# Half of the first matrix in 512-byte pieces, transposed by VectorE in place of TensorE

## The chip, the cores and the metric

The kernel runs on one core of a Trainium2 chip. Its metric is the device time of one execution in microseconds (us). The core has five engines with queues of their own: TensorE (PE in the profile, its weight loads PEld), VectorE (DVE), ScalarE (ACT), GpSimd (POOL) and SyncE (SP), which here issues nearly all DMAs. They wait for each other and for the DMAs through semaphores.

## The reference

Sixteen matrices x of 512 by 512 are each multiplied from the left by a matrix T that an index picks out of 100, and added to the product. Index 0 would pick the last matrix.

```python
def reference(x, itok_B_1_98, L0_cond_T):
    ...
        Tb = T[fwd_steps - 1]
        return jnp.einsum('bij,bjk->bik', Tb, x)
    x = x + _L0_cond_ref(x, itok_B_1_98, L0_cond_T)
    return x
```

With x and T of type float32, out[b] = (T[itok[b] - 1] + I) x[b].

## The kernel before

A stage is the work on one of the 16 matrices. Its output is cut into four row blocks r = 0 to 3; block r holds the rows 4m + r, so that lane m of all four blocks holds four neighbouring rows. x lies in SBUF with rows 4p to 4p + 3 on lane p (c = 0 to 3 counts them). For a block r, TensorE needs T transposed: for each c a square of 128 by 128 with T's column 4p + c on lane p. These squares are the stationary operand, and x[c], 512 columns wide, streams past them into the PSUM bank acc_ps of the block.

Float32 is split into a rounded part and the rest, for both operands: ScalarE writes the rounded parts x_hi (L324) and Tt_hi (L329, L334), VectorE the rests x_lo (L401) and Tt_lo (L408). Each row block takes hi times hi, hi times lo and lo times hi for four values of c: 12 products of 512 columns (L240), 48 a stage, 768 in all. The identity matrix is added to T's own diagonal before the transposition, which gives the "x +" of the reference.

Matrices 1 to 15 come as 512-byte pieces: `load_T` issues four DMAs, one for each group of 32 lanes, each with 32 x 16 pieces of 128 numbers (L186). GpSimd adds the identity (L166), and VectorE transposes 32 by 32 blocks, one instruction for each row block (L390, from T_sb to Tt_sb). Tt_sb exists once, and each matrix overwrites it.

Matrix 0 is treated in another way: four DMAs bring natural rows of 2,048 bytes, one row block each (T_rows in the profile, L211). VectorE adds the identity to block 0 (L427), GpSimd to the others (L159), and TensorE transposes a block by four products with the identity matrix (L271) into a PSUM bank of slot 1, from which ScalarE and VectorE read it (L329, L408). The transposition of block r + 1 stands in TensorE's program between the products of block r that need Tt_hi and those that need Tt_lo.

The order of work is written out by hand for each engine, and each engine follows its own list. SP issues in this order: the indices, the four row blocks of matrix 0, four pieces of T of matrix 1, x of matrix 1, x and T of matrix 2, and then the loop. x of matrix 0 is issued by ScalarE. In ScalarE's list the wait for x of matrix 1 stands after the copy of result block 1 and ahead of the rounding of block 3 of matrix 0:

```python
            round_T0(2)
            take(0, 0, 1)
            act.wait_ge(x_loaded[1], MOVED)
            round_x(1, 0)
            round_T0(3)
```

Of the kernel before, what the change touches and what calls it, by code (L numbers as in the profile page):

```python
# [30 lines left out]
F32 = mybir.dt.float32  # L31
F32R = mybir.dt.float32r
P = 128

BLK = 32
G = P // BLK


def cond_resid_kernel(nc: bass.Bass, x: bass.AP, itok: bass.AP, T: bass.AP, out: bass.AP):
# [22 lines left out]

    out_rows = out.rearrange("b (m r) k -> b m r k", r=C)

    def lanes(g):
        return slice(g * BLK, (g + 1) * BLK)

# [4 lines left out]
    with ctx:  # L72
        def sb(name, shape, dt):
            return ctx.enter_context(nc.sbuf_tensor(name, shape, dt))

        def sem(name):
            return ctx.enter_context(nc.semaphore(name))
# [16 lines left out]
                  for s in range(SLOTS)]  # L94


        T0_rows = sb("T0_rows", [P, C, D], F32)
        itok_sb = sb("itok_sb", [1, B], itok.dtype)
        Tt0_ps = [acc_ps[1][r][:].rearrange("p (c m) -> p c m", c=C) for r in range(C)]

# [13 lines left out]

        mask_built = sem("mask_built")
        T_ready = sem("T_ready")
        Tt_ready = sem("Tt_ready")
        x_hi_ready = sem("x_hi_ready")
        x0_right_hi_ready = sem("x0_right_hi_ready")
# [10 lines left out]
        def own_diagonal(s):  # L130
# [3 lines left out]
            return bass.AP(tensor=whole.tensor, offset=whole.offset,  # L134
                           ap=[partitions, [D // BLK * column[0], P * BLK // D], [slot + column[0], D // BLK]])

        block = ctx.enter_context(nc.Block())

        @block.gpsimd
        def _(pool):  # L140
            nc.gpsimd.memset(identity[:], 0.0).then_inc(zeroed, 1)
            pool.wait_ge(zeroed, 1)
            nc.gpsimd.affine_select(out=identity[:], in_=identity[:], compare_op=ALU.not_equal, fill=1.0,  # L143
                                    base=0, pattern=[[-1, P]], channel_multiplier=1).then_inc(identity_ready, 1)
            nc.gpsimd.memset(diagonal_mask[:], 0.0).then_inc(mask_built, 1)
            pool.wait_ge(identity_ready, 1)

            for g in range(G):
                pool.wait_ge(mask_built, g + 1)
                nc.gpsimd.affine_select(out=diagonal_mask[:], in_=diagonal_mask[:], compare_op=ALU.not_equal,  # L150
                                        fill=1.0, base=-g * (BLK + P * BLK // D),
                                        pattern=[[-1, P * BLK // D], [0, D // BLK]],
                                        channel_multiplier=1).then_inc(mask_built, 1)

            pool.wait_ge(T0_ready, 1)
            for r in range(1, C):
                pool.wait_ge(T0_loaded[r], MOVED)
                own = T0_rows[:, r, r::C]
                nc.gpsimd.tensor_tensor(own, own, identity[:], ALU.add).then_inc(T0_ready, 1)  # L159
            pool.wait_ge(mask_built, G + 1)  # L160

            def add_identity(s, loads):

                pool.wait_ge(T_loaded[s], T_MOVED * loads)
                mask = diagonal_mask[:].rearrange("p (a s) -> p a s", s=D // BLK)
                nc.gpsimd.tensor_tensor(own_diagonal(s), own_diagonal(s), mask, ALU.add).then_inc(T_ready, 1)  # L166

            with pool.Fori(0, TURNS) as turn:
                for s in range(SLOTS):
                    add_identity(1 - s, turn + 1)  # L170
            add_identity(1, TURNS + 1)

        @block.sync
        def _(sp):
            def picked(b):

                t = sp.value_load(itok_sb[0:1, bass.ds(b, 1)], min_val=1 - K, max_val=K)  # L177
                return bass.ds((t + (K - 1)) % K, 1)

            def load_x(b, s):  # L180
                sp.dma_start(x_sb[s][:], x_rows[bass.ds(b, 1)].rearrange("o p c k -> (o p) c k")
                             ).then_inc(x_loaded[s], 16)

            def load_T(t, s):
                for g in range(G):
                    sp.dma_start(T_sb[s][lanes(g)], T_cols[t, g].rearrange("o a h n -> (o a) h n")  # L186
                                 ).then_inc(T_loaded[s], 16)

            def store(b, s):

                sp.wait_ge(y_ready, (b + 1) * C)
                sp.dma_start(out_rows[bass.ds(b, 1)].rearrange("o m r k -> (o m) r k"), y_sb[s][:]
                             ).then_inc(y_stored[s], 16)

            def reload(b, s, used_before=True):

                t = picked(b)

                sp.wait_ge(x_lo_ready, (b - 1) * HALVES)
                load_x(b, s)  # L200

                if used_before:
                    sp.wait_ge(Tt_ready, (b - 2) * C)
                load_T(t, s)


            sp.dma_start(itok_sb[:], itok.rearrange("(a n) -> a n", a=1)).then_inc(itok_loaded, 16)
            sp.wait_ge(itok_loaded, MOVED)
            t = picked(0)
            for r in range(C):  # L210
                sp.dma_start(T0_rows[:, r], T_rows[t, :, r].rearrange("o m j -> (o m) j")  # L211
                             ).then_inc(T0_loaded[r], 16)
            load_T(picked(1), 1)
            load_x(1, 1)
            reload(2, 0, used_before=False)
            with sp.Fori(0, RELOAD_TURNS) as turn:
                for s in range(SLOTS):
                    b = turn * SLOTS + s
                    reload(b + 3, 1 - s)
                    store(b, s)  # L220
            reload(B - 1, 1)
            store(B - 4, 0)
            store(B - 3, 1)
            store(B - 2, 0)

            for r in range(C - 1):
                sp.wait_ge(y_ready, (B - 1) * C + r + 1)
                sp.dma_start(out_rows[B - 1, :, r], y_sb[1][:, r]).then_inc(y_stored[1], 16)
            sp.wait_ge(last_left_ready, 1)
            sp.dma_start(out_rows[B - 1, :, C - 1, LEFT], y_sb[1][:, C - 1, LEFT]).then_inc(last_left_stored, 16)  # L230

            sp.wait_ge(y_stored[0], MOVED * B // SLOTS)
            sp.wait_ge(y_stored[1], MOVED * (B // SLOTS - 1 + C - 1))
            sp.wait_ge(last_left_stored, MOVED)
            sp.wait_ge(last_right_stored, MOVED)

        @block.tensor
        def _(pe):
# [35 lines left out]
            def first_stage():  # L274

                pe.wait_ge(Tt_hi_ready, 1)
                for half, ready in enumerate((x_hi_ready, x0_right_hi_ready)):
                    pe.wait_ge(ready, 1)
                    for c in range(half * HC, (half + 1) * HC):
                        product(0, 0, c, Tt_hi, x_hi, first=(c == 0))  # L280
                transpose_T0(1)
                pe.wait_ge(Tt_lo_ready, 1)
                for c in range(C):
                    product(0, 0, c, Tt_lo, x_hi)
                for half in range(HALVES):
                    pe.wait_ge(x_lo_ready, half + 1)
                    for c in range(half * HC, (half + 1) * HC):
                        last = product(0, 0, c, Tt_hi, x_lo, last=(c == C - 1))
                last.then_inc(multiplied, 1)
                for r in range(1, C):  # L290
                    pe.wait_ge(Tt_hi_ready, r + 1)
                    for c in range(C):
                        product(0, r, c, Tt_hi, x_hi, first=(c == 0))
                        product(0, r, c, Tt_hi, x_lo)
                    if r + 1 < C:
                        transpose_T0(r + 1)
                    pe.wait_ge(Tt_lo_ready, r + 1)
                    for c in range(C):
                        last = product(0, r, c, Tt_lo, x_hi, last=(c == C - 1))
                    last.then_inc(multiplied, 1)  # L300
# [20 lines left out]
        def _(act):  # L321
# [9 lines left out]
            def round_T(b, s, r):  # L331

                act.wait_ge(Tt_ready, (b - 1) * C + r + 1)
                nc.scalar.copy(Tt_hi[s][:, r], Tt_sb[:, r]).then_inc(Tt_hi_ready, 1)  # L334

            def take(b, s, r):

                act.wait_ge(multiplied, b * C + r + 1)
                nc.scalar.copy(y_sb[s][:, r], acc_ps[s][r][:]).then_inc(y_ready, 1)  # L339
# [16 lines left out]
            round_T0(0)  # L356
            round_T0(1)
            take(0, 0, 0)
            round_T0(2)
            take(0, 0, 1)  # L360
            act.wait_ge(x_loaded[1], MOVED)
            round_x(1, 0)
            round_T0(3)
            round_x(1, 1)
            round_T(1, 1, 0)
            take(0, 0, 2)
# [20 lines left out]
        def _(dve):  # L387
# [42 lines left out]
            rest_of_x(None, 0, 1)  # L430
            rest_of_T(0, 0, 1, from_sb=False)

            dve.wait_ge(T_ready, 1)
            transpose(1, 0)
            transpose(1, 1)
            rest_of_T(0, 0, 2, from_sb=False)
            transpose(1, 2)
            transpose(1, 3)
            rest_of_T(0, 0, 3, from_sb=False)
            rest_of_T(1, 1, 0)  # L440
            rest_of_x(1, 1, 0)
            rest_of_x(1, 1, 1)
# [31 lines left out]
```

## Time and profile before

| | |
|---|---|
| time of the runs, median (lowest to highest) | 191.03 us (190.83 to 191.06), 3 runs |
| time of the profiled execution | 191.01 us |
| its span, first to last instruction | 189.2 us |
| PE busy | 182.9 us, 97% of the span |
| PEld, DVE, ACT, POOL busy | 151.7, 139.5, 100.4, 14.2 us |
| products of line 240 | 256 x 94.9, 94.4 and 71.2 us busy |
| transpositions by PE (L271) | 16 of 128 columns, 3.0 us busy |
| transpositions by DVE (L390) | 60, 64.8 us, 1,109 ns each |
| DMA | 50.40 MB, mean 266 GB/s |

Matmuls overlap each other, so the pace of TensorE is read from the distance of their starts and not from their durations. Times in the rows are counted from the start of the span. A transfer's time "to landing" counts from the start of its issue. The profile's names leave the buffer number out: acc_ps is any of the eight banks.

### The profile page before, as it was taken

To read this page: it belongs to the slowest core of one execution; us is meant where nothing else is said; L and a number is where in the kernel's file an instruction comes from. 1 tells how busy PE (TensorE), PEld (TensorE's weight loads), DVE (VectorE), ACT (ScalarE), POOL (GpSimd) and SP (SyncE) were. 2 spreads that over 40 slices of the span, in tenths; PEclk is the share of its full clock that TensorE was granted. 3 is DMA by queue.
4 is the path that set the end of the run, shared out by engine and by line. 5 is a ranking of instruction groups with operands and counts; after the bars stand their busy time and mean duration, and the time that the engine had idled before them with its cause. 6 is when DMAs were issued, how large, how long until landed. Compare 5 with 4: busy or idle time off the path is not lost.

```text
span 189.2 us, 2701 instructions
## 1 busy us (share of the span) xinstructions
PE 182.9 (97%) x808; PEld 151.7 (80%) x808; DVE 139.5 (74%) x158; ACT 100.4 (53%) x161; POOL 14.2 (8%) x29
## 2 busy tenths in 40 slices
PE   6799999999999999999999999999999999999992
PEld 6688888888888888888888878888888888888881
DVE  0637989788686968679577796989779696987700
ACT  2325946482845538265282754658284554828421
POOL 4221020201010010100101001010100001010000
PEclk9999999999999999999999999999999999999998
DMA  5899979999999999999999999999999999962173
GB/s 208 286 234 404 201 232 232 402 209 378 225 326 285 231 374 163 361 223 241 349 178 355 236 292 319 237 369 208 395 219 335 285 308 305 265 257 87 52 281 111
DMA packets 37447, 50.40 MB, mean 266 GB/s; under 512 B 1602, under 2 KB 32578, under 8 KB 33474
## 3 DMA queue, kind: packets, MB, share of 16 engines
q1 hardware_dynamic: 37154, 49.16, 97.6%
q10 hardware_dynamic: 288, 1.18, 1.8%
q8 instruction: 2, 0.03, 0.1%
q14 instruction: 3, 0.02, 0.0%
HBM read 33.55 MB, written 16.78 MB: 266 GB/s over the span
## 4 chain that ended last, share of the span: by engine, by line
PE 94%; DMA 2%; SPq 0%; ACT 0%; issue 0%; DVE 0%; DVEq 0%
PE acc_ps L240 92%; DMA T_rows<-in_L_cond_T_dram 2%; PE acc_ps L271 1%; DMA itok_sb<-in_itok_B_dram 1%; PE acc_ps L304 1%; SPq L177 0%; DVE T_rows L427 0%; ACT y_sb L380 0%; ACT y_sb L381 0%; SPq L211 0%; DVEq L425 0%
## 5 line engine op out<-in xcount | busy, mean ns | idle before, releaser
L240 PE MATMUL acc_ps<-x_hi,Tt_hi 128*128 128x512 f32 x256 | 94.9, 392 | 0.0
L240 PE MATMUL acc_ps<-x_lo,Tt_hi 128*128 128x512 f32 x256 | 94.4, 390 | 0.0
L390 DVE STREAM_TRANSPOSE Tt_sb<-T_sb 128x512 f32<-128x512 f32 x60 | 64.8, 1109 | 12.5 <-POOL T_sb L166 12.5
L240 PE MATMUL acc_ps<-x_hi,Tt_lo 128*128 128x512 f32 x256 | 71.2, 390 | 0.0
L240 PEld LDWEIGHTS acc_ps<-x_hi,Tt_hi 128*128 128x128 f32 x256 | 48.4, 190 | 10.3 <-ACT Tt_hi L329 0.4
L240 PEld LDWEIGHTS acc_ps<-x_lo,Tt_hi 128*128 128x128 f32 x256 | 47.9, 188 | 10.3 <-DVE x_lo L401 0.3
L240 PEld LDWEIGHTS acc_ps<-x_hi,Tt_lo 128*128 128x128 f32 x256 | 47.9, 188 | 9.8
L408 DVE TENSOR_TENSOR Tt_lo<-Tt_sb,Tt_hi 128x512 fp32r<-128x512 f32 x60 | 40.4, 677 | 18.9 <-ACT Tt_hi L334 17.1
L334 ACT CAST Tt_hi<-Tt_sb 128x512 fp32r<-128x512 f32 x60 | 37.1, 620 | 32.4 <-DVE Tt_sb L390 32.4
L324 ACT CAST x_hi<-x_sb 128x1024 fp32r<-128x1024 f32 x31 | 32.6, 1052 | 38.9 <-DMA out_dram<-y_sb 35.5
L339 ACT COPY y_sb<-acc_ps 128x512 f32<-128x512 f32 x63 | 36.5, 582 | 5.2 <-PE acc_ps L240 5.1
L401 DVE TENSOR_TENSOR x_lo<-x_sb,x_hi 128x1024 fp32r<-128x1024 f32 x32 | 38.9, 1218 | 0.0
L166 POOL TENSOR_TENSOR T_sb<-T_sb,diagonal_mask 128x128 f32<-128x128 f32 x15 | 9.5, 632 | 148.0 <-DMA T_sb<-in_L_cond_T_dram 148.0
L304 PE MATMUL acc_ps<-identity 128*128 128x128 f32 x24 | 5.7, 427 | 1.5 <-POOL identity L143 1.5
L304 PEld LDWEIGHTS acc_ps<-identity 128*128 128x128 f32 x24 | 5.3, 331 | 1.5 <-POOL identity L143 1.5
L329 ACT CAST Tt_hi<-acc_ps 128x512 fp32r<-128x512 f32 x4 | 2.3, 586 | 6.3 <-PE acc_ps L271 6.3
L423 DVE CAST x_hi<-x_sb 128x1024 fp32r<-128x1024 f32 x1 | 0.7, 694 | 5.6 <-DMA x_sb<-in_x_dram 5.6
L271 PE MATMUL acc_ps<-identity,T_rows 128*128 128x128 f32 x16 | 3.0, 319 | 1.3 <-DVE T_rows L427 1.3
L408 DVE TENSOR_TENSOR Tt_lo<-acc_ps,Tt_hi 128x512 fp32r<-128x512 f32 x4 | 2.7, 666 | 2.0 <-ACT Tt_hi L329 2.0
L271 PEld LDWEIGHTS acc_ps<-identity,T_rows 128*128 128x128 f32 x16 | 2.6, 208 | 1.8 <-DVE T_rows L427 1.6
L159 POOL TENSOR_TENSOR T_rows<-T_rows,identity 128x128 f32<-128x128 f32 x3 | 2.5, 834 | 4.9 <-DMA T_rows<-in_L_cond_T_dram 4.8
L324 ACT ACT_TABLE_LOAD x1 | 1.3, 1283 | 1.1 <-PEq L463 1.1
(11 smaller groups left out, 3.6 us busy)
## 6 DMA issues: line engine op xcount, KB each, us to landing
T_sb<-in_L_cond_T_dram SPq DMA_DIRECT2D x60, 256.0 KB, 8.3
x_sb<-in_x_dram SPq DMA_DIRECT2D x15, 1024.0 KB, 8.9
out_dram<-y_sb SPq DMA_DIRECT2D x15, 1024.0 KB, 10.8
x_sb<-in_x_dram ACTq DMA_DIRECT2D x1, 1024.0 KB, 4.8
T_rows<-in_L_cond_T_dram SPq DMA_DIRECT2D x4, 256.0 KB, 3.9
out_dram<-y_sb SPq DMA_DIRECT2D x3, 256.0 KB, 3.5
out_dram<-y_sb SPq DMA_DIRECT2D x1, 128.0 KB, 2.1
out_dram<-y_sb ACTq DMA_DIRECT2D x1, 128.0 KB, 2.3
```

Of the source, the lines that this page charges most:

```text
L159: nc.gpsimd.tensor_tensor(own, own, identity[:], ALU.add).then_inc(T0_ready, 1)
L166: nc.gpsimd.tensor_tensor(own_diagonal(s), own_diagonal(s), mask, ALU.add).then_inc(T_ready, 1)
L240: return nc.tensor.matmul(acc_ps[s][r][:], T_part[s][:, r, c], x_part[s][:, c], start=first, stop=last)
L271: last = nc.tensor.transpose(Tt0_ps[r][:, c], T0_rows[:, r, c::C], identity[:])
L304: nc.tensor.matmul(acc_ps[1][C - 1][:, 0:P], identity[:], identity[:], start=True, stop=True)
L324: nc.scalar.copy(x_hi[s][:, cs], x_sb[s][:, cs]).then_inc(x_hi_ready, 1)
L329: nc.scalar.copy(Tt_hi[0][:, r], Tt0_ps[r]).then_inc(Tt_hi_ready, 1)
L334: nc.scalar.copy(Tt_hi[s][:, r], Tt_sb[:, r]).then_inc(Tt_hi_ready, 1)
L339: nc.scalar.copy(y_sb[s][:, r], acc_ps[s][r][:]).then_inc(y_ready, 1)
L390: nc.vector.transpose(Tt_sb[:, r].rearrange("p c (a h) -> p h c a", a=BLK), T_sb[s][:, r::C].rearrange("p h (n c) -> p h c n", n=BLK)).the ...
L401: nc.vector.tensor_tensor(x_lo[s][:, cs], x_sb[s][:, cs], x_hi[s][:, cs].bitcast(F32), ALU.subtract).then_inc(x_lo_ready, 1)
L408: nc.vector.tensor_tensor(Tt_lo[s][:, r], whole, Tt_hi[s][:, r].bitcast(F32), ALU.subtract).then_inc(Tt_lo_ready, 1)
```

## The change

Row blocks 2 and 3 of matrix 0 no longer come as natural rows. Eight DMAs, one for each group of 32 lanes and each of the two row blocks, bring them as 32 x 4 pieces of 128 numbers (512 bytes) into a new tile T0_blocks. GpSimd waits for all eight and adds the identity to both blocks in one instruction. VectorE transposes them by two instructions of the shape that it uses for other matrices, into the places 2 and 3 of Tt_sb; ScalarE rounds them from there, and VectorE takes the rest from there. TensorE's transpositions of blocks 2 and 3 are gone. Since Tt_sb is shared, VectorE now waits for its rest of block 3 of matrix 0 before it transposes blocks 2 and 3 of matrix 1 into the same places.

```diff
+    T_blocks = T.rearrange("t (a u r) (g n) -> t g a u r n", a=BLK, r=C, g=G)
...
-        T0_rows = sb("T0_rows", [P, C, D], F32)
+        PE_ROWS = 2
+        T0_rows = sb("T0_rows", [P, PE_ROWS, D], F32)
+        T0_blocks = sb("T0_blocks", [P, C, C - PE_ROWS, C * BLK], F32)
...
+        def own_block_diagonal():
+
+            whole = T0_blocks[:]
+            partitions, (u, _), (v, _), (column, _) = whole.ap
+            return bass.AP(tensor=whole.tensor, offset=whole.offset + PE_ROWS * column,
+                           ap=[partitions, [D // BLK * column, P * BLK // D], [u + C * column, C],
+                               [v + column, C - PE_ROWS]])
...
             pool.wait_ge(T0_ready, 1)
-            for r in range(1, C):
+            for r in range(1, PE_ROWS):
                 pool.wait_ge(T0_loaded[r], MOVED)
                 own = T0_rows[:, r, r::C]
                 nc.gpsimd.tensor_tensor(own, own, identity[:], ALU.add).then_inc(T0_ready, 1)
             pool.wait_ge(mask_built, G + 1)
+            pool.wait_ge(T0_blocks_loaded, MOVED * G * (C - PE_ROWS))
+            own = own_block_diagonal()
+            mask = diagonal_mask[:].rearrange("p (a u r) -> p a u r", u=C, r=C)[:, :, :, PE_ROWS:]
+            nc.gpsimd.tensor_tensor(own, own, mask, ALU.add).then_inc(T0_blocks_ready, 1)
...
-            for r in range(C):
+            for r in range(PE_ROWS):
                 sp.dma_start(T0_rows[:, r], T_rows[t, :, r].rearrange("o m j -> (o m) j")
                              ).then_inc(T0_loaded[r], 16)
+            for g in range(G):
+                for v in range(C - PE_ROWS):
+                    sp.dma_start(T0_blocks[lanes(g), :, v],
+                                 T_blocks[t, g, :, :, PE_ROWS + v].rearrange("o a u n -> (o a) u n")
+                                 ).then_inc(T0_blocks_loaded, 16)
             load_T(picked(1), 1)
...
-                    if r + 1 < C:
+                    if r + 1 < PE_ROWS:
                         transpose_T0(r + 1)
...
+            def round_T0_block(r):
+
+                act.wait_ge(Tt0_sb_ready, r - PE_ROWS + 1)
+                nc.scalar.copy(Tt_hi[0][:, r], Tt_sb[:, r]).then_inc(Tt_hi_ready, 1)
+
...
-            round_T0(2)
+            round_T0_block(2)
             take(0, 0, 1)
             act.wait_ge(x_loaded[1], MOVED)
             round_x(1, 0)
-            round_T0(3)
+            round_T0_block(3)
...
+            dve.wait_ge(T0_blocks_ready, 1)
+            for r in range(PE_ROWS, C):
+                nc.vector.transpose(Tt_sb[:, r].rearrange("p c (a u) -> p u c a", a=BLK),
+                                    T0_blocks[:, :, r - PE_ROWS].rearrange("p u (n c) -> p u c n", n=BLK)
+                                    ).then_inc(Tt0_sb_ready, 1)
+            rest_of_T(0, 0, 2)
             dve.wait_ge(T_ready, 1)
             transpose(1, 0)
             transpose(1, 1)
-            rest_of_T(0, 0, 2, from_sb=False)
+            rest_of_T(0, 0, 3)
+            dve.wait_ge(Tt_lo_ready, 4)
             transpose(1, 2)
             transpose(1, 3)
-            rest_of_T(0, 0, 3, from_sb=False)
             rest_of_T(1, 1, 0)
```

SP's list before, from the row blocks of matrix 0 to x of matrix 1 (a DMA is shown as destination, source and shape; TENSOR_LOAD reads an index out of SBUF):

```order
L211 DMA T_rows<-in_L_cond_T_dram 128x512
L211 ISA
L211 DMA T_rows<-in_L_cond_T_dram 128x512
L177 TENSOR_LOAD itok_sb
L177 ISA x2
L186 ISA
L186 DMA T_sb<-in_L_cond_T_dram 32x16x128
```

The same place in the changed kernel, from the second of the remaining row blocks; five further pairs of the same two rows are left out ahead of the first one shown:

```order
L233 DMA T_blocks<-in_L_cond_T_dram 32x4x128
L233 ISA
L233 DMA T_blocks<-in_L_cond_T_dram 32x4x128
L233 ISA
L233 DMA T_blocks<-in_L_cond_T_dram 32x4x128
L195 TENSOR_LOAD itok_sb
L195 ISA x2
L204 ISA
L204 DMA T_sb<-in_L_cond_T_dram 32x16x128
```

Two DMAs of 128 x 512 numbers are replaced by eight of 32 x 4 x 128, and everything that SP issues later stands six DMAs further down its list.

VectorE's list before, from its last work on block 1 of matrix 0 to x_lo of matrix 1 (the semaphores that an instruction waits for are in brackets):

```order
L408 TENSOR_TENSOR Tt_lo<-acc_ps_1,Tt_hi 128x512 [waits Tt_hi_ready]
L390 STREAM_TRANSPOSE Tt_sb<-T_sb 128x4x128 [waits T_ready]
L390 STREAM_TRANSPOSE Tt_sb<-T_sb 128x4x128
L408 TENSOR_TENSOR Tt_lo<-acc_ps_2,Tt_hi 128x512 [waits Tt_hi_ready]
L390 STREAM_TRANSPOSE Tt_sb<-T_sb 128x4x128 x2
L408 TENSOR_TENSOR Tt_lo<-acc_ps_3,Tt_hi 128x512 [waits Tt_hi_ready]
L408 TENSOR_TENSOR Tt_lo<-Tt_sb,Tt_hi 128x512 [waits Tt_hi_ready]
L401 TENSOR_TENSOR x_lo<-x_sb,x_hi 128x1024 [waits x_hi_ready] x2
```

And in the changed kernel:

```order
L436 TENSOR_TENSOR Tt_lo<-acc_ps_1,Tt_hi 128x512 [waits Tt_hi_ready]
L463 STREAM_TRANSPOSE Tt_sb<-T_blocks 128x4x128 [waits T0_blocks_ready]
L463 STREAM_TRANSPOSE Tt_sb<-T_blocks 128x4x128
L436 TENSOR_TENSOR Tt_lo<-Tt_sb,Tt_hi 128x512 [waits Tt_hi_ready]
L418 STREAM_TRANSPOSE Tt_sb<-T_sb 128x4x128 [waits T_ready]
L418 STREAM_TRANSPOSE Tt_sb<-T_sb 128x4x128
L436 TENSOR_TENSOR Tt_lo<-Tt_sb,Tt_hi 128x512 [waits Tt_hi_ready]
L418 STREAM_TRANSPOSE Tt_sb<-T_sb 128x4x128 [waits Tt_lo_ready]
L418 STREAM_TRANSPOSE Tt_sb<-T_sb 128x4x128
L436 TENSOR_TENSOR Tt_lo<-Tt_sb,Tt_hi 128x512 [waits Tt_hi_ready]
L429 TENSOR_TENSOR x_lo<-x_sb,x_hi 128x1024 [waits x_hi_ready] x2
```

Two transpositions are new ahead of those of matrix 1, and the rest of block 3 of matrix 0 has moved from behind the transpositions of blocks 2 and 3 of matrix 1 to ahead of them.

## Rows read from the trace of the kernel before

**Rows 1.** Chain of waits in order of time: start us, us, what.

```profile
18.14 0.47 PE acc_ps L271 x4
18.61 167.11 PE acc_ps L240 x736
```

**Rows 2.** Timeline of SP's DMA issues: start us, us, engine, line, instruction.

```profile
4.29 0.72 SPq L211 DMA_DIRECT2D T_rows<-in_L_cond_T_dram  x1
...
5.19 0.33 SPq L211 DMA_DIRECT2D T_rows<-in_L_cond_T_dram  x1
...
6.36 3.01 SPq L186 DMA_DIRECT2D T_sb<-in_L_cond_T_dram  x4
9.42 0.61 SPq L181 DMA_DIRECT2D x_sb<-in_x_dram  x1
```

**Rows 3.** DMA issues at 3.18, 5.19, 6.36, 8.81, 9.42: KB, us to landing.

```profile
T_rows<-in_L_cond_T_dram SPq DMA_DIRECT2D x1, 256.0 KB, 3.3
...
T_rows<-in_L_cond_T_dram SPq DMA_DIRECT2D x1, 256.0 KB, 4.5
...
T_sb<-in_L_cond_T_dram SPq DMA_DIRECT2D x1, 256.0 KB, 4.5
...
T_sb<-in_L_cond_T_dram SPq DMA_DIRECT2D x1, 256.0 KB, 6.0
...
x_sb<-in_x_dram SPq DMA_DIRECT2D x1, 1024.0 KB, 7.6
```

**Rows 4.** Windows: us, busy PE, PEld, DVE, ACT, POOL, then PEclk, DMA share, GB/s.

```profile
6.00:6.60 0.60, 0.00 (x0) 0.00 (x0) 0.31 (x2) 0.60 (x1) 0.00 (x0) 1.00 0.84 246
...
10.80:11.40 0.60, 0.60 (x6) 0.56 (x5) 0.00 (x0) 0.15 (x1) 0.18 (x1) 1.00 1.19 227
...
16.20:16.80 0.60, 0.60 (x4) 0.49 (x4) 0.60 (x2) 0.49 (x1) 0.00 (x0) 1.00 1.01 423
...
188.00:189.20 1.20, 0.00 (x0) 0.00 (x0) 0.00 (x0) 0.00 (x0) 0.00 (x0) 0.50 0.00 0
```

**Rows 5.** Timeline of ACT: start us, us, instruction, idle time before it.

```profile
13.09 0.59 ACT L339 COPY y_sb<-acc_ps 128x512 f32<-128x512 f32 x1 [1.26 <-PE acc_ps L240]
...
17.07 1.05 ACT L324 CAST x_hi<-x_sb 128x1024 fp32r<-128x1024 f32 x1 [0.17 <-DMA x_sb<-in_x_dram]
18.65 0.59 ACT L329 CAST Tt_hi<-acc_ps 128x512 fp32r<-128x512 f32 x1 [0.53 <-PE acc_ps L271]
19.13 1.05 ACT L324 CAST x_hi<-x_sb 128x1024 fp32r<-128x1024 f32 x1
20.08 0.62 ACT L334 CAST Tt_hi<-Tt_sb 128x512 fp32r<-128x512 f32 x1
```

**Rows 6.** Timeline of PE at the starts of blocks and stage 1.

```profile
12.89 0.39 PE L240 MATMUL acc_ps<-x_hi,Tt_hi 128*128 128x512 f32 x1
...
19.38 0.41 PE L240 MATMUL acc_ps<-x_hi,Tt_hi 128*128 128x512 f32 x1
...
22.14 0.61 PE L240 MATMUL acc_ps<-x_hi,Tt_hi 128*128 128x512 f32 x2
22.60 0.62 PE L240 MATMUL acc_ps<-x_hi,Tt_lo 128*128 128x512 f32 x2
23.05 0.62 PE L240 MATMUL acc_ps<-x_lo,Tt_hi 128*128 128x512 f32 x2
```

**Rows 7.** Timeline of DVE up to x_lo of matrix 1.

```profile
11.86 0.69 DVE L408 TENSOR_TENSOR Tt_lo<-acc_ps,Tt_hi 128x512 fp32r<-128x512 f32 x1 [1.28 <-ACT Tt_hi L329]
15.39 2.11 DVE L390 STREAM_TRANSPOSE Tt_sb<-T_sb 128x512 f32<-128x512 f32 x2 [2.84 <-POOL T_sb L166]
17.40 0.64 DVE L408 TENSOR_TENSOR Tt_lo<-acc_ps,Tt_hi 128x512 fp32r<-128x512 f32 x1
17.97 2.14 DVE L390 STREAM_TRANSPOSE Tt_sb<-T_sb 128x512 f32<-128x512 f32 x2
20.01 0.64 DVE L408 TENSOR_TENSOR Tt_lo<-acc_ps,Tt_hi 128x512 fp32r<-128x512 f32 x1
20.73 0.69 DVE L408 TENSOR_TENSOR Tt_lo<-Tt_sb,Tt_hi 128x512 fp32r<-128x512 f32 x1
21.34 2.35 DVE L401 TENSOR_TENSOR x_lo<-x_sb,x_hi 128x1024 fp32r<-128x1024 f32 x2
```

More of the change, by code:

```diff
@@ L116, in cond_resid_kernel @@
         T_ready = sem("T_ready")
+        T0_blocks_loaded, T0_blocks_ready = sem("T0_blocks_loaded"), sem("T0_blocks_ready")
+        Tt0_sb_ready = sem("Tt0_sb_ready")
         Tt_ready = sem("Tt_ready")
```

## The prediction

> **What bounds the kernel now.** I read the chain of waits first. From 18.61 us on it is 736 products of TensorE in one piece, 167.11 us, which is 0.227 us each [rows 1]: whatever delays TensorE after that point for good delays the end by as much, and nothing later can win it back, since a stage of 48 products takes its 10.9 us in any case. Before that, TensorE's transpositions of matrix 0 stand on the chain as pieces of 0.47 us per row block [rows 1]. So the change is decided between 12 and 26 us. For that stretch I read the timelines of the engines (when TensorE starts a block, when ScalarE and VectorE deliver what it needs), then the times to landing of the loads, then windows that show the rate at which the DMAs move each kind of piece. The reader is to see in the timeline of ScalarE one row above all: at 17.07 us it waited for x of matrix 1, then rounded half of it, and only then came to block 3 of matrix 0 [rows 5].
>
> **What TensorE gains.** Two groups of four transpositions go, 2 x 0.47 = 0.94 us [rows 1]. Twelve products take 22.14 - 19.38 = 2.76 us [rows 6]. Without transpositions and without waits block 1, which starts at 12.89, is followed by block 2 at 15.65, block 3 at 18.41 and stage 1 at 21.17, against 22.14 before: 0.97 us earlier, the transpositions and a few hundredths of waits behind them.
>
> **Block 2: hidden.** VectorE is free at 11.86 + 0.69 = 12.55 and was idle for the 2.84 us up to 15.39 [rows 7]. The two new transpositions take 2.01 us there (15.39 to 17.40 for two of the same shape). If the pieces are ready by then, ScalarE, free at 13.09 + 0.59 = 13.68 [rows 5], rounds block 2 at about 13.7 and is done at 14.4 (0.62 us for a cast out of Tt_sb), 1.2 us ahead of 15.65. The pieces: the last is issued at about 8.5 (below), lands by 11.8 even if it takes the 3.3 us of a whole 256 KB row block [rows 3], and the identity costs 0.59 us more (T of matrix 1 landed at 8.81 + 6.0 = 14.80, VectorE started at 15.39). That is 12.4. Without this cover, at the longest issue pitch below, block 2 is late by 0.7 us; that is swallowed by the larger wait ahead of block 3.
>
> **What SP does.** Two issues become eight. On SP a row block took 0.33 us of issue at best and 0.72 at worst, with 0.18 us between (4.29 + 0.72 to 5.19), so one issue every 0.51 to 0.90 us; the three from 3.18 to 5.19 average 0.67, and four of T of matrix 1, which have four times as many pieces, go by at 0.77 [rows 2, 3]. No row shows an issue of 32 x 4 pieces. I take 0.60, between 0.51 and 0.67, since the number of pieces, 128, is that of a row block. Eight take 4.80 us, so the last is done at 4.29 + 4.80 - 0.18 = 8.91 where it was 5.52; reading the next index takes 0.84 as before (5.52 to 6.36), and T of matrix 1 is first issued at 9.75, 3.39 us later than before.
>
> **When T and x of matrix 1 land.** Before, the first quarter of T landed at 6.36 + 4.5 = 10.86, queued behind the last row block (5.19 + 4.5 = 9.69), the last quarter at 14.80: 3.94 us for three quarters more [rows 3]. These 512-byte pieces move at 227 GB/s in a window in which the DMA engines are fully busy, the 8,192-byte rows of x at 423 [rows 4]. After the change the first quarter finds an empty queue. I give it the 3.3 us of the first row block, the shortest landing of a 256 KB load: 13.05, and the last quarter at 16.99, 2.19 us later than before. Bounds: with a pitch of 0.51 it is 1.47 later, with 0.67 it is 2.75, with a pitch of 0.60 and 4.5 us to the first landing 3.39. If SP were no limit at all, the DMAs themselves would: 0.52 MB of 512-byte pieces at 227 GB/s are 2.31 us, against 2.14 for two row blocks before (three landed within 9.69 - 6.48 = 3.21), 0.17 later. x of matrix 1 lands 2.22 us behind T (9.42 + 7.6 = 17.02), at the rate of its rows, so it shifts with T: ScalarE sees it at 17.07 + 2.19 = 19.26.
>
> The Trainium skill ("DMA: Bandwidth & Descriptors", Issuing engines are not separate DMA queues) says that the time to initiate a DMA is usually small relative to the DMA itself. The trace does not agree for pieces of this size: a 64 KB issue costs SP at least 0.51 us and the DMA engines 0.29 (65,536 bytes at 227 GB/s). By the rule the sum would be that of the first rival below.
>
> **The wait that takes over.** ScalarE's list has x of matrix 1 ahead of block 3 of matrix 0. Let X be the time at which ScalarE sees x. A half of x takes 0.95 us to the next start (19.13 to 20.08), the cast of block 3 0.62, TensorE starts 0.13 behind that (18.65 + 0.59 to 19.38) [rows 5, 6]: block 3 starts at X + 1.70. With X unchanged that would be 18.77, with X = 19.26 it is 20.96, 2.55 us after TensorE was ready. Stage 1 follows at X + 4.46 = 23.72.
>
> Queued behind the same wait is VectorE's rest of block 3, which now has to be complete before two transpositions of matrix 1, because they overwrite its source. It starts at X + 1.62 (0.95 + 0.62 + 0.05) and takes 0.75 until it has landed; then the two transpositions (2.04, from 17.97 to 20.01), the rest of block 0 of matrix 1 (0.61 to 0.72, say 0.65) and half of x_lo (1.22): X + 6.28 [rows 7]. TensorE takes it 0.1 later, at X + 6.38. It wants it at X + 4.46 + 0.91 (22.14 to 23.05) [rows 6], so it waits about 1.0 us more in stage 1. Before, that product started at 23.05 = X + 5.98: the new order of VectorE costs 0.40 us by itself even if no load is late, more than the whole gain of the transpositions leaves.
>
> **Sum.** The product that needs x_lo starts at 19.26 + 6.38 = 25.64 in place of 23.05: +2.59 us = 2.19 from the late loads + 0.40 from the order. The second half of x_lo and the later rests follow VectorE at 1.1 and 0.6 us each, ahead of TensorE's 0.91 and 2.76, so nothing more is lost in the stage; T and x of matrix 2 shift with the rest. From the profiled 191.01 us (span 189.2) this gives 193.60; the median of the runs, 191.03, is the same within 0.02. I predict 193.6 us.
>
> **Rivals.**
> 1. SP is no limit. The pieces are issued faster than the DMAs take them, so only 0.17 us of shift is left: 0.17 + 0.40 = +0.57, 191.6 us. For it: in the stretch after 6.00 the DMA share was 0.84, so there is a little room [rows 4]. Against it: 0.51 us to issue what takes 0.29 to move.
> 2. TensorE's clock falls in its new wait of 2.55 us. After the last product the granted clock reads 0.50, the 1.2 GHz level; in the stretch 6.00 to 6.60, where TensorE did nothing, it stayed at 1.00 [rows 4], in a break of about 1.3 us. At half clock block 3 takes 5.52 instead of 2.76, stage 1 starts at 26.48, and the x_lo product at 27.4 if the clock is back by then: +4.4, 195.4 us.
> 3. Faster: the 512-byte pieces move at the rate of long rows. Place: the 0.52 MB in front of T of matrix 1. At 423 GB/s they take 1.24 us and not 2.14, X is 0.90 earlier at 16.17, the x_lo product at 22.55: -0.50, 190.5 us. It decides from X below 23.05 - 6.38 = 16.67 on. Against it: T of matrix 1, in pieces of the same 512 bytes, moves at 227 GB/s, and SP's issue would have to be free as well. The Trainium skill (the same page, Specifications) gives 512 bytes as the least transfer for line rate, by which this rival would hold; the trace does not agree, with 227 GB/s beside 423.
>
> **How the numbers follow.** Forecast 0.74; its own range is 192.4 (a shift of 1.0, between the DMA bound of 0.17 and the 1.47 of the shortest pitch) to 194.8 (a shift of 3.39). Rival 1 0.11, rival 2 0.10, rival 3 0.05. The range of 8 in 10 is 191.9 to 195.1: it takes in half way to rival 1 and stops short of rival 2. A measurement of this kernel tells 0.2%, 0.38 us, from no change. Faster by more: 0.05, rival 3. Within: 0.05, from shifts between rivals 1 and 3. Slower: 0.90, the forecast, rival 2 and nearly all of rival 1.
>
> **What would show it.** Eight SP issues about 0.6 us apart and T of matrix 1 first issued near 9.75; POOL's add for matrix 1 near 17; ScalarE's first cast of x of matrix 1 near 19.3, waiting for a DMA; TensorE idle for about 2.5 us ahead of block 3 with ScalarE as releaser, and for about 1 us in stage 1 with VectorE's x_lo; VectorE's two new transpositions between 12.6 and 14.8; the unbroken run of products from there on as long as before. I am wrong if x of matrix 1 arrives before 17.5, if TensorE starts stage 1 before 22.1, or if products after 28 us start further apart than 0.23 us.

## The result, and the profile after

The changed kernel takes 196.84 us in the median of four runs, against 190.93 before: a ratio of 1.0281, 95% interval 1.0234 to 1.0329. The profiled execution took 196.59 us, 5.58 more than that of before (191.01). Slower was forecast, but with 193.6 and at most 195.1 the size was not. One of the four runs, of 201.84 us, is disturbed; this ratio and those below leave such runs out, the medians count them.

The page of the changed kernel, first the granted clock in 40 slices, then the chain that ended last, by engine and by line:

```profile
PEclk9789669999999999999999999999999999999999
...
PE 87%; SPq 5%; DMA 4%; ACT 1%; issue 1%
PE acc_ps L263 87%; DMA x_sb<-in_x_dram 4%; SPq L233 3%; SPq L204 1%; DMA itok_sb<-in_itok_B_dram 1%; SPq L195 1%; ACT x_hi L347 1%; SPq L229 0%; ACT Tt_hi L362 0%; ACT y_sb L408 0%; ACT y_sb L409 0%
```

The chain now runs through SP's issues (L233 are the pieces of matrix 0) and the load of x of matrix 1 before it reaches TensorE, and the granted clock has two dips in the first 30 us. SP's issues are where it begins; the columns are start, us, instruction:

```profile
2.97 0.92 SPq L229 DMA_DIRECT2D T_rows<-in_L_cond_T_dram  x2
4.07 6.01 SPq L233 DMA_DIRECT2D T_blocks<-in_L_cond_T_dram  x8
10.92 2.83 SPq L204 DMA_DIRECT2D T_sb<-in_L_cond_T_dram  x4
13.80 1.57 SPq L199 DMA_DIRECT2D x_sb<-in_x_dram  x2
```

Eight issues take 6.01 us, 0.75 each; one of them, in the middle of the row, is 0.56 us of issue and 0.19 of the instructions between. T of matrix 1 goes out at 10.92 where it was 6.36 [rows 2]. The times to landing (first and last quarter of T of matrix 1, then its x):

```profile
T_sb<-in_L_cond_T_dram SPq DMA_DIRECT2D x1, 256.0 KB, 3.3
...
T_sb<-in_L_cond_T_dram SPq DMA_DIRECT2D x1, 256.0 KB, 4.9
...
x_sb<-in_x_dram SPq DMA_DIRECT2D x1, 1024.0 KB, 7.0
```

The last quarter lands at 13.18 + 4.9 = 18.08, 3.28 us later than before, and x at 20.80, 3.78 later [rows 3]. ScalarE, TensorE and VectorE behind it (these answer to rows 5, 6 and 7):

```profile
20.83 1.04 ACT L347 CAST x_hi<-x_sb 128x1024 fp32r<-128x1024 f32 x1 [4.19 <-DMA x_sb<-in_x_dram]
21.78 0.61 ACT L362 CAST Tt_hi<-Tt_sb 128x512 fp32r<-128x512 f32 x1
22.45 0.79 PE L263 MATMUL acc_ps<-x_hi,Tt_hi 128*128 128x512 f32 x1 [3.71 <-ACT Tt_hi L362]
23.04 0.63 PE L263 MATMUL acc_ps<-x_lo,Tt_hi 128*128 128x512 f32 x1
23.15 2.17 DVE L418 STREAM_TRANSPOSE Tt_sb<-T_sb 128x512 f32<-128x512 f32 x2
25.77 2.37 DVE L429 TENSOR_TENSOR x_lo<-x_sb,x_hi 128x1024 fp32r<-128x1024 f32 x2
27.73 0.86 PE L263 MATMUL acc_ps<-x_hi,Tt_hi 128*128 128x512 f32 x2
28.89 0.62 PE L263 MATMUL acc_ps<-x_lo,Tt_hi 128*128 128x512 f32 x2
```

TensorE idles 3.71 us ahead of block 3, as the prediction has it with 2.55, and ScalarE's cast of block 3 releases it. But then the 12 products of block 3 take 27.73 - 22.45 = 5.28 us in place of 2.76. The windows (us, busy PE, PEld, DVE, ACT, POOL, then PEclk, DMA share, GB/s) show why:

```profile
9.60:10.80 1.20, 1.20 (x5) 0.86 (x4) 0.67 (x1) 0.00 (x0) 0.00 (x0) 0.50 0.31 82
15.60:16.80 1.20, 1.20 (x7) 0.98 (x6) 0.00 (x0) 0.59 (x1) 0.00 (x0) 1.00 1.31 228
22.80:24.00 1.20, 1.20 (x4) 0.91 (x4) 1.17 (x2) 1.20 (x3) 0.00 (x0) 0.50 1.22 210
25.20:26.40 1.20, 1.20 (x4) 0.96 (x3) 1.20 (x3) 0.18 (x1) 0.00 (x0) 0.50 1.23 215
```

The granted clock reads 0.50, the 1.2 GHz level, through block 3. The first row is the early dip: block 0 of matrix 0 runs largely in it and block 1 starts at 13.12 in place of 12.89, which the wait ahead of block 3 hides. Two more things stand there. Around the last of SP's eight issues and its reading of the next index (9.60 to 10.80) the DMA engines are 0.31 busy and move 82 GB/s (0.34 and 92 GB/s from 8.00 to 10.00, all of it inside the eight issues): they wait for SP. And the 512-byte pieces of T again move at 228 GB/s when SP has issued them all.

### The profile page after: what moved, and what is told of

The parts are those of the page before. It is cut to its first block, busy times and chain, and to the rows that moved or that the text cites. A ratio compares the mean times of both kernels' runs of the same rounds, so it can differ in the third digit from the quotient of the medians.

```text
span 194.8 us, 2705 instructions
## 1 busy us (share of the span) xinstructions
PE 184.2 (95%) x800; PEld 152.2 (78%) x800; DVE 142.2 (73%) x160; ACT 102.7 (53%) x161; POOL 14.0 (7%) x28
## 4 chain that ended last, share of the span: by engine, by line
PE 87%; SPq 5%; DMA 4%; ACT 1%; issue 1%
PE acc_ps L263 87%; DMA x_sb<-in_x_dram 4%; SPq L233 3%; SPq L204 1%; DMA itok_sb<-in_itok_B_dram 1%; SPq L195 1%; ACT x_hi L347 1%; SPq L229 0%; ACT Tt_hi L362 0%; ACT y_sb L408 0%; ACT y_sb L409 0%
## 5 line engine op out<-in xcount | busy, mean ns | idle before, releaser
L263 PE MATMUL acc_ps<-x_hi,Tt_hi 128*128 128x512 f32 x256 | 96.6, 399 | 3.7 <-ACT Tt_hi L362 3.7
L436 DVE TENSOR_TENSOR Tt_lo<-Tt_sb,Tt_hi 128x512 fp32r<-128x512 f32 x62 | 42.9, 696 | 24.7 <-ACT Tt_hi L357 22.6
L263 PEld LDWEIGHTS acc_ps<-x_hi,Tt_hi 128*128 128x128 f32 x256 | 49.3, 193 | 14.4 <-ACT Tt_hi L362 4.1
L263 PEld LDWEIGHTS acc_ps<-x_hi,Tt_lo 128*128 128x128 f32 x256 | 48.6, 190 | 10.3
L294 PE MATMUL acc_ps<-identity,T_rows 128*128 128x128 f32 x8 | 1.7, 348 | 1.9 <-DVE T_rows L455 1.9
L352 ACT CAST Tt_hi<-acc_ps 128x512 fp32r<-128x512 f32 x2 | 1.2, 586 | 4.3 <-PE acc_ps L294 4.3
L294 PEld LDWEIGHTS acc_ps<-identity,T_rows 128*128 128x128 f32 x8 | 1.4, 218 | 2.4 <-DVE T_rows L455 2.1
L436 DVE TENSOR_TENSOR Tt_lo<-acc_ps,Tt_hi 128x512 fp32r<-128x512 f32 x2 | 1.4, 692 | 2.1 <-ACT Tt_hi L352 2.1
L463 DVE STREAM_TRANSPOSE Tt_sb<-T_blocks 128x512 f32<-128x512 f32 x2 | 2.1, 1113 | 0.0
```

The source lines that it names most:

```text
L263: return nc.tensor.matmul(acc_ps[s][r][:], T_part[s][:, r, c], x_part[s][:, c], start=first, stop=last)
L294: last = nc.tensor.transpose(Tt0_ps[r][:, c], T0_rows[:, r, c::C], identity[:])
L436: nc.vector.tensor_tensor(Tt_lo[s][:, r], whole, Tt_hi[s][:, r].bitcast(F32), ALU.subtract).then_inc(Tt_lo_ready, 1)
L463: nc.vector.transpose(Tt_sb[:, r].rearrange("p c (a u) -> p u c a", a=BLK), T0_blocks[:, :, r - PE_ROWS].rearrange("p u (n c) -> p u c n", ...
```

## The experiments

All traces can be read by three times: X, at which ScalarE's first cast of x of matrix 1 starts; the start of block 3; and the start of the x_lo product of stage 1. From that product to the end of the execution it is 167.7 to 168.2 us in every trace below but two (169.2 with two issues, 170.6 in the second trace of the changed kernel), before and after alike, so its start measures what a kernel lost at the beginning.

| kernel | X | block 3 | x_lo product | x_lo product - X | clock in block 3 | profiled run |
|---|---|---|---|---|---|---|
| before | 17.07 | 19.38 | 23.05 | 5.98 | full | 191.01 |
| changed | 20.83 | 22.45 | 28.89 | 8.06 | half | 196.59 |
| six extra issues | 20.82 | 22.47 | 26.18 | 5.36 | full | 193.91 |
| two issues | 17.19 | 18.80 | 23.39 | 6.20 | full | 192.62 |
| four issues | 18.28 | 19.90 | 24.50 | 6.22 | full | 192.36 |
| block 3 first | 20.38 | 18.74 | 25.17 | 4.79 | full | 193.38 |
| eight filling products | 21.65 | 23.27 | 27.86 | 6.21 | full | 195.68 |
| sixteen filling products | 21.43 | 23.05 | 27.65 | 6.22 | full | 195.50 |

The theory (S) was that SP's issues make T and x of matrix 1 late and that the long wait lets the clock fall. The rivals were VectorE's new work and wait (V), the rate of 512-byte pieces (D), the number of pieces in an issue (C), and that the clock costs nothing (N).

**Six issues more in the kernel before.** Only loads into a spare tile are added, behind the last row block:

```diff
+            for n in range(6):
+                sp.dma_start(spare[lanes(n % G), :, n // G],
+                             T_blocks[t, n % G, :, :, 2 + n // G].rearrange("o a u n -> (o a) u n")
+                             ).then_inc(spare_loaded, 16)
             load_T(picked(1), 1)
```

> The kernel before, with six extra loads of 32 x 4 pieces of 512 bytes into a spare tile, issued by SP between matrix 0 and T of matrix 1; engines compute as before. Theory S (SP's issues make T and x of matrix 1 late, and the long wait lets TensorE's clock fall): ScalarE sees x of matrix 1 near 20.8 us in place of 17.07, block 3 of matrix 0 starts 1.7 us later, near 22.5, at half clock takes about 5.3 us, and the x_lo product of stage 1 starts near 28.7: 4.5 to 6 us slower than before, 195.4 to 196.9 us. Rival V (the new transpositions and the new wait on VectorE cost the time): the order on VectorE is that of before, so under 1 us slower.

Measured: 195.32 us in the median, ratio 1.0246 (1.0194 to 1.0297). The median is just under the forecast; the profiled execution, of 193.91 us, is the shortest of the four. In the trace x of matrix 1 came at 20.82, as late as in the changed kernel, with VectorE's list as before:

```profile
20.82 1.05 ACT L332 CAST x_hi<-x_sb 128x1024 fp32r<-128x1024 f32 x1 [2.27 <-DMA x_sb<-in_x_dram]
22.47 0.43 PE L248 MATMUL acc_ps<-x_hi,Tt_hi 128*128 128x512 f32 x1
26.18 0.61 PE L248 MATMUL acc_ps<-x_lo,Tt_hi 128*128 128x512 f32 x2
```

V alone is out: six issues cost 3.1 us (26.18 against 23.05) without any change to the computation. The clock did not fall in this trace, against the expectation: block 3 took 2.80 us. TensorE's transposition of block 3 and its wait for a rest of T lie in the break and split it, which may be why; that was not tried apart. Between the old and the new order of VectorE, at the same late X and full clock, lie 6.21 - 5.36 = 0.85 us.

**Two issues in place of eight.** The pieces of 512 bytes stay, in loads of 128 lanes:

```diff
-            for g in range(G):
-                for v in range(C - PE_ROWS):
-                    sp.dma_start(T0_blocks[lanes(g), :, v],
-                                 T_blocks[t, g, :, :, PE_ROWS + v].rearrange("o a u n -> (o a) u n")
-                                 ).then_inc(T0_blocks_loaded, 16)
+            for v in range(C - PE_ROWS):
+                sp.dma_start(T0_blocks[:, :, v],
+                             T_rows[t, :, PE_ROWS + v].rearrange("o m (u n) -> (o m) u n", u=C)
+                             ).then_inc(T0_blocks_loaded, 16)
```

> The changed kernel, with the two late row blocks of matrix 0 brought by two loads of 128 x 4 pieces of 512 bytes in place of eight of 32 x 4; the numbers of these two row blocks are then not those of the matrix. The same bytes in the same piece size, six issues fewer. Theory S: T of matrix 1 is issued near 6.4 to 6.8 us, x of matrix 1 is seen at 17.1 to 17.6, the clock stays up, and what is left is the 0.4 us of VectorE's order and up to 0.5 of late x: 191.3 to 191.9 us. Rival V: as slow as the changed kernel, 196 to 197. Rival D (the rate of 512-byte pieces makes the loads late, not their number of issues): x of matrix 1 still near 20, over 194 us.

Measured: 192.46 us, ratio 1.006 (1.0028 to 1.0093). SP's two issues, T of matrix 1, and the x_lo product:

```profile
4.08 0.40 SPq L232 DMA_DIRECT2D T_blocks<-in_L_cond_T_dram  x1
...
4.66 0.67 SPq L232 DMA_DIRECT2D T_blocks<-in_L_cond_T_dram  x1
...
6.17 3.00 SPq L204 DMA_DIRECT2D T_sb<-in_L_cond_T_dram  x4
...
23.39 0.73 PE L262 MATMUL acc_ps<-x_lo,Tt_hi 128*128 128x512 f32 x2 [0.40 <-DVE x_lo L428]
```

The same bytes in the same pieces, and X is back at 17.19: D is out as the main cause. The product is 0.34 us later than before: 0.12 of a late X and 0.22 of VectorE's order. The expected 191.3 to 191.9 was missed from above by 0.6, and the trace shows where: 1.4 us are lost in a later stage, where an x_lo product starts at 156.50 behind a chain that goes back over ScalarE to a store of the output. Why this kernel's stages meet such a wait, and most others here don't, stays open.

**Four issues in place of eight.** One load brings both row blocks of a lane group, 32 x 8 pieces:

```diff
+            for g in range(G):
+                sp.dma_start(T0_blocks[lanes(g)],
+                             T_blocks[t, g, :, :, PE_ROWS:].rearrange("o a u v n -> (o a) u v n")
+                             ).then_inc(T0_blocks_loaded, 16)
```

> The changed kernel, with the pieces of both late row blocks of a lane group in one load: four issues of 32 x 8 pieces in place of eight of 32 x 4, the same bytes and pieces, the result complete. Theory S (the time goes with the number of SP's issues, 0.75 us each): T of matrix 1 is first issued near 7.9 us in place of 10.92, ScalarE sees x of matrix 1 at 17.6 to 18.1, block 3 starts 1.6 us later, the clock stays up, the x_lo product starts at X + 6.2, near 24.0: 1.0 us slower than before, 191.8 to 192.4 us. Rival C (an issue costs by its number of pieces): an issue takes 0.7 us or more and half of the gain is lost, 193.5 or more. Rival D (the rate of 512-byte pieces): x of matrix 1 stays at 20 or later.

Measured: 192.47 us, just over the upper end expected, ratio 1.0072 (1.0044 to 1.0101); by the ratios 5.4 us of loss have become 1.4.

```profile
4.08 3.08 SPq L232 DMA_DIRECT2D T_blocks<-in_L_cond_T_dram  x4
8.02 2.86 SPq L204 DMA_DIRECT2D T_sb<-in_L_cond_T_dram  x4
...
18.28 1.04 ACT L346 CAST x_hi<-x_sb 128x1024 fp32r<-128x1024 f32 x1 [1.90 <-DMA x_sb<-in_x_dram]
...
24.50 0.73 PE L262 MATMUL acc_ps<-x_lo,Tt_hi 128*128 128x512 f32 x2 [0.40 <-DVE x_lo L428]
```

Four issues take 3.08 us, 0.77 each with twice the pieces. The bound of 0.7 us that C was given could not decide, since an issue of half the pieces already took 0.75; but a cost by the number of pieces is out, as loads of 32 lanes cost 0.75 to 0.77 us on SP with 4, 8 or 16 pieces in a lane. T went out at 8.02 (expected 7.9), X was 0.2 to 0.7 later than expected, and the product came at X + 6.22.

**Block 3 first.** In the changed kernel, ScalarE rounds block 3 ahead of its wait for x of matrix 1:

```diff
             round_T0_block(2)
+            round_T0_block(3)
             take(0, 0, 1)
             act.wait_ge(x_loaded[1], MOVED)
             round_x(1, 0)
-            round_T0_block(3)
```

> The changed kernel, with ScalarE's rounding of block 3 of matrix 0 moved ahead of its wait for x of matrix 1. Theory S: x of matrix 1 is as late as in the changed kernel, near 20.8 us, but block 3 starts near 18.7, VectorE's rest of block 3 no longer waits, the transpositions of matrix 1 run from 18.7 to 22.8 in one piece, stage 1 starts near 23.4 and its x_lo product near 25.3: 2.3 us slower than before, 193.2 us, or up to 194.3 if the clock falls in the later wait. Rival V (the wait on VectorE for its own rest of block 3 costs the time): no more than 1 us less than the changed kernel.

Measured: 194.82 us, ratio 1.0224 (1.0153 to 1.0296); the runs spread from 193.38 to 196.21. The profiled one, of 193.38 us, is within 0.2 us of the forecast, with X 0.4 earlier than taken there:

```profile
20.38 2.00 ACT L347 CAST x_hi<-x_sb 128x1024 fp32r<-128x1024 f32 x2 [3.57 <-DMA x_sb<-in_x_dram]
...
25.17 0.73 PE L263 MATMUL acc_ps<-x_lo,Tt_hi 128*128 128x512 f32 x2 [0.41 <-DVE x_lo L429]
```

Block 3 started at 18.74 and the clock held. The median lies 0.5 us above the upper end that was expected; so the place of the wait in ScalarE's list is a part of the cost in the trace, while the times show a gain of 2 us at most, with overlapping intervals.

**The clock.** Eight more products of the identity stand ahead of TensorE's wait for block 3:

```diff
                 for r in range(1, C):
+                    if r == C - 1:
+                        warm_up(FILL)
                     pe.wait_ge(Tt_hi_ready, r + 1)
```

> The changed kernel, with eight more products of the identity with itself in TensorE's list, ahead of its wait for block 3 of matrix 0, where it idles from 18.7 to 22.45 us; they write a bank that is not in use. Theory S: the granted clock stays at 1.00 through block 3 and stage 1, block 3 takes 2.8 us in place of 5.3, VectorE's x_lo is the last to come at 27.0, and 1.6 to 1.9 us come back: 194.8 to 195.2 us. Rival N (the fall of the clock is hidden behind VectorE): within 0.4 us of the changed kernel.

Measured: 196.52 us, ratio 1.0289 (1.0233 to 1.0345): the median gave back nothing that can be told, as N has it. The trace did: full clock, the x_lo product at X + 6.21 in place of 8.06, but with X 0.82 later. The two do not agree. The changed kernel itself and this one were measured again:

> The changed kernel itself once more, beside the others on the same chip. Theory S: x of matrix 1 is seen within 0.8 us of 20.8, TensorE's clock falls once or twice before 29 us, and the x_lo product of stage 1 starts 8.0 us after x if the clock has fallen by then and 6.2 after it if not; 195.5 to 197.2 us.

Measured: 195.84 us, ratio 1.0229 (1.0169 to 1.0289). The trace, of the execution of 200.12 us, has X at 21.35, the clock at half in block 3, and the x_lo product at 29.55, X + 8.20.

> The changed kernel a third time, as the base for the two kernels with more products beside it on the same chip. Both theories: 195.4 to 197.2 us.

Measured: 196.19 us, ratio 1.0264 (1.0215 to 1.0314). The trace has X at 21.89, the clock at half in block 3, and the x_lo product at 29.57, X + 7.68.

> The changed kernel with eight more products of the identity ahead of TensorE's wait for block 3 of matrix 0, once more. Theory S: in the trace the clock reads 1.00 from block 3 on and the x_lo product starts 6.2 us after ScalarE sees x of matrix 1, 1.8 less than with the clock fallen; in the times this shows as far as the clock falls in the runs of the changed kernel without them, 0.5 to 1.8 us less than that kernel in the same series. Rival N (the fall of the clock costs the runs nothing): within 0.4 us of it.

Measured: 199.04 us, ratio 1.0377 (1.0269 to 1.0485). The expectation failed, and the trace shows on what:

```profile
17.33 1.95 PE L329 MATMUL acc_ps<-identity 128*128 128x128 f32 x16
...
23.53 0.79 PE L263 MATMUL acc_ps<-x_hi,Tt_hi 128*128 128x512 f32 x1 [4.26 <-ACT Tt_hi L364]
```

The eight products took 1.95 us of a wait of 6.20 and left 4.26 us of idle time; the clock fell all the same, and the x_lo product came at 29.77, X + 7.86. The third kernel had the same fault:

> The same, with twelve in place of nine products of the identity at the very start too, so that TensorE's first break, from 5.1 to 7.0 us, is shorter as well. Theory S: the clock reads 1.00 throughout; the early fall was hidden behind block 2 and 3, so no more than 0.3 us less than with the eight alone. Rival E (the early fall is what makes the difference between runs): 1 us or more less than with the eight alone.

Measured: 196.63 us, ratio 1.0283 (1.02 to 1.0365). With twelve products at the start the break of TensorE behind them was 1.07 us and the trace has no early dip, but TensorE still idled for 2.85 us ahead of block 3 and the clock fell there. Nine products can do the same: over all 15 traces this first break was 1.07 to 1.69 us in the eleven without an early dip and 1.88 to 2.67 in the four with one. By the ratios the time is 1.8 us under that of the eight alone, the size that rival E has, but the intervals overlap, the trace of the eight in this series shows no early dip that the twelve could have removed, and the changed kernel without any filling took 196.19 in the same series. So E is not shown, and not excluded for the runs without a trace. Then sixteen, in one series with the changed kernel:

> The changed kernel with sixteen products of the identity in place of eight ahead of the wait for block 3 of matrix 0. Eight took 1.95 us at full clock and left TensorE idle for 1.9, 4.3 and 2.9 us in three traces; the clock held in the first and fell in the others. Sixteen take 3.9 us and leave 0 to 1.6 us. Theory S: the clock reads 1.00 from there on in the trace, the x_lo product starts 6.2 us after ScalarE sees x of matrix 1, and the median is 1.0 to 1.9 us under that of the changed kernel in the same series. Rival N (the fall costs the runs nothing): within 0.4 us of it.

> The changed kernel once more as the base of the same series. Theory S: 195.4 to 197.2 us, the clock fallen at block 3 in the trace and the x_lo product about 8 us after x of matrix 1. Rival N: the same time with the clock up.

Measured: 195.94 us with them, ratio 1.025 (1.0205 to 1.0294), and 197.85 without, over the 195.4 to 197.2 expected, ratio 1.036 (1.0312 to 1.0408). TensorE with the sixteen, and its windows (us, busy PE, PEclk, DMA share, GB/s), first with them, then without:

```profile
18.40 3.73 PE L329 MATMUL acc_ps<-identity 128*128 128x128 f32 x32
...
23.05 0.50 PE L263 MATMUL acc_ps<-x_hi,Tt_hi 128*128 128x512 f32 x1 [0.92 <-ACT Tt_hi L364]
...
27.65 0.73 PE L263 MATMUL acc_ps<-x_lo,Tt_hi 128*128 128x512 f32 x2 [0.40 <-DVE x_lo L431]
...
22.60:25.40 2.80, 2.35 (x10) 1.00 1.19 225
```

```profile
18.50:22.40 3.90, 0.00 (x0) 0.95 1.01 418
22.60:25.40 2.80, 2.80 (x7) 0.50 1.19 214
25.40:27.60 2.20, 2.20 (x11) 0.99 1.13 201
```

The wait filled, the clock stays and the product comes at X + 6.22. Without the filling it fell; in this trace it was back within block 3, and the product came at 27.66, X + 6.73. So the fall costs 0.5 (this trace), 1.5 (the third), 1.85 (the first) and 2.0 us (the second) over 6.2. The two ratios lie apart and go the same way, but the changed kernel's own ratio runs from 1.0229 to 1.036 from series to series. The mean granted clock is on record for every run: 0.972 to 0.991 in all 19 of the changed kernel, 0.988 to 1.000 in the six with sixteen products. Four of those six read 1.000 and still took 194.94 us or more, 3.7 us over the median before in that series (191.2): the larger part of the loss is there with the clock up. That the clock falls and what it does in a trace is shown; its mean share of the runs is not settled.

**In search of a better kernel.** Four issues and block 3 first:

> The four loads of 32 x 8 pieces, and ScalarE's rounding of block 3 of matrix 0 ahead of its wait for x of matrix 1. Theory S: x of matrix 1 near 17.9 us, block 3 starts unhindered near 18.6, VectorE comes to x_lo of matrix 1 near 21.3, the x_lo product starts near 22.5 in place of 23.05: 190.3 to 190.8 us, a little faster than before. Rival D (late loads keep it): 192 us or more.

Measured: 191.2 us, ratio 0.9997 (0.9964 to 1.003); X was 19.00, 1.1 us later than expected. And the four loads issued by ScalarE:

> As the last one, but with the four loads of pieces issued by ScalarE, which reads the first index itself and is otherwise idle there; a cast of the indices ahead brings its table load forward. SP goes from two row blocks straight to T of matrix 1. Theory S: T of matrix 1 is first issued near 4.9 us, but its last quarter lands no earlier than 14 to 15 since the DMA engines have the same bytes to move; x of matrix 1 near 16.9, the x_lo product near 22.1 in place of 23.05, 189.9 to 190.4 us: 0.3 to 0.6% faster than before. Rival D: the loads of two queues take turns, T of matrix 1 or the pieces come later than before, and it is 191 us or more.

Measured: 191.53 us, ratio 1.0016 (0.9981 to 1.0051), with X at 18.38 where 16.9 was expected. The x_lo products of the two:

```profile
23.57 0.73 PE L262 MATMUL acc_ps<-x_lo,Tt_hi 128*128 128x512 f32 x2 [0.40 <-DVE x_lo L428]
```

```profile
23.30 0.73 PE L259 MATMUL acc_ps<-x_lo,Tt_hi 128*128 128x512 f32 x2
```

Both come 0.3 to 0.5 us after the 23.05 of before, although SP issued T of matrix 1 at 4.70 in the second. There T was ready for VectorE at 16.71, against 15.39 before [rows 7], as rival D had it, so the way from the loads to x_lo is still what ends last. Neither kernel can be told from the one before; the loss is undone, and nothing is won.

## Why the prediction was right and wrong

**The bound, and where it is decided: held.** Behind the x_lo product of stage 1 the executions are alike. The break at block 3 and its releaser were where they were forecast, with 3.71 us for 2.55. The second wait, on x_lo, is there at full clock: with two issues that product starts 1.73 us behind the start of stage 1 (21.66), 0.82 more than before, where about 1.0 was forecast. In the changed kernel it is gone, since the slow products of block 3 let VectorE come first.

**What TensorE gains, and the cover of block 2: held.** The pieces were ready at 11.88 + 0.40 = 12.28, VectorE's transpositions started at 12.69 (12.6 forecast), and block 2 waited for nothing. Block 1, taken at 12.89, began 0.23 later, behind the early dip of the clock.

**What SP does: wrong, the first step that failed.** The prediction took 0.60 us for an issue because 32 x 4 pieces are as many as a row block has. It is 0.75. T of matrix 1 was issued at 10.92 and not 9.75. The row that was right had been read and set aside: four loads of T, of 32 lanes too, at 0.77 each [rows 2]. Four, eight and sixteen pieces in a lane cost the same, so the number of pieces was the wrong thing to go by.

**Landings: held but for the end.** The first quarter took 3.3 us to land, as taken, and the other three 3.86 more (3.94). x came 2.75 behind T, 0.48 more than the 2.27 carried over. X at 20.83 instead of 19.26 is thus 1.17 of issue, 0.48 of x, less 0.08. X itself is not sharp: the same list on SP gave 20.4 to 21.9 in nine traces. T of matrix 1, issued within 0.02 us in all of them, was ready for GpSimd between 18.02 and 19.66; what moves it was not tried.

**VectorE's order: right in kind, its size off.** X + 6.20 to 6.22 at full clock in four traces against the X + 6.38 worked out: 0.22 to 0.24 us over before's 5.98, not 0.40. That is the price if no load is late. With x late the old order is ready sooner, at X + 5.36 with six extra issues, and there the new one costs 0.85.

**The clock: wrong, the second step that failed.** The sum put the fall at nothing. It stood as the second rival with a chance of 0.10 and 195.4 us, and it came true. The clock fell in all four traces of the changed kernel, after 3.71, 4.72, 5.15 and 5.70 us without a product. The break of about 1.3 us with a full clock, which the prediction set against it [rows 4], said nothing about one of 3.7.

Together, in the first trace: 3.76 us of late loads, 0.23 of order and 1.85 of clock make 5.84 for the x_lo product, and 5.58 for the execution. The forecast had 2.19, 0.40 and nothing. Taken from the kernel with six extra issues, the same time splits into 3.13 of late loads, 0.85 of order and 1.85 of clock. Late loads and order alone would have given 195.0 us, just inside the range; in this trace it is the clock that carries the time out of it. With the sixteen products, where the clock stayed up, an X of 21.43 was enough for 195.5.

The Trainium skill ("DMA: Bandwidth & Descriptors", Issuing engines are not separate DMA queues) says that the time to initiate a DMA is usually small relative to the DMA itself. The runs agree with that here even less than the prediction had it: an issue takes SP 0.75 us, and its 64 KB move in 0.29 (an estimate, at the 227 GB/s of [rows 4]).

## What to carry to other kernels

Price an issue by a row of the same form (lanes and dimensions), not of the same number of pieces, and multiply by the queue's length up to the load that somebody waits for: six more issues of 0.75 us cost over 3 us on a path where the transfers themselves had room. Before moving work off the busiest engine, look which load its next step waits for, and whether the move puts more ahead of that load. A new wait on TensorE costs its length and, if the clock falls in it, slower products behind it; both belong in the likeliest case when the wait is long.

## What the runs showed that was not expected

Loads of 32 lanes took SP 0.56 to 0.60 us of issue (some that came first 0.71 to 0.74), with 128 numbers to a piece and 4, 8 or 16 pieces in a lane; loads of 128 lanes with one row each 0.33 to 0.40, once 0.72 [rows 2], and the two of 128 lanes with four pieces 0.40 and 0.67. A product of the identity is two passes in the trace, and a pass took 0.12 us in the middle of the program (16 in 1.95 us).
